# A decoder layer on one core: x and context handed over with columns first, ternary weights' sources in blocks, values stored through ScalarE's queue

## The chip, the cores and the metric

The kernel runs on 1 core of one Trainium2 chip. The metric is the device time of one execution in microseconds (us), lower is better. Before the change it is 1646.01 us, the median of 3 runs (1645.82 to 1647.03).

## The reference, cut to what matters

Batch B = 2, sequence S = 2048, width 512, 16 heads, all float32. Three blocks, each followed by a residual and a layer norm:

```python
paths = sigmoid(x @ Wp + bp)                      # 16 heads x depth 5
sim   = cumprod(pq * pk + (1 - pq) * (1 - pk)).sum(-1) / 5   # causal mask
x = layernorm(x + softmax(sim) @ (x @ Wv) @ Wo)              # tree attention
q, k, v = x @ Wq + bq, ctx @ Wk + bk, ctx @ Wv + bv          # ctx has 77 rows
x = layernorm(x + (softmax(mask(q k^T / sqrt(32))) @ v) @ Wo + bo)
w_tern = clip(round(w / mean(abs(w))), -1, 1) * mean(abs(w)) # gate, up, down
x = layernorm(x + bitlinear(silu(bitlinear(x, w_gate)) * bitlinear(x, w_up), w_down))
```

## The kernel before

Every engine runs its own written-out instruction stream; the streams meet through semaphores, and each of the four stages is a block that begins only when all engines have ended the block before. The stages are features and values (`features_and_values`), tree attention, cross attention (with the weights' preparation between its jobs), and the feed-forward.

**Features and values.** The 4096 rows of x go through in 8 chunks of 512 rows, each in NT = 4 tiles of 128. TensorE first turns a tile (`turn(g)`, 4 transposes against the identity into a PSUM bank), ScalarE copies it out (`keep_xT`, L380), and then TensorE multiplies it by the joint weights of values and features, 512 + 80 columns in two halves of 296 (`project(g)`, L332). In this stage the profile shows each such float32 matmul as two. ScalarE keeps the first 296 columns (`keep_v`, L388), VectorE the rest (`keep_vz`, L435 and L436). PSUM has two places for a projected tile, so `project(g)` waits until tile g - 2 has been kept. After the four tiles of a chunk ScalarE takes a tanh (L393), VectorE makes 32 features for each head (`products`, `features`, L443 to L455), and SyncE (SP), whose queue issues every DMA of this kernel, turns the features with four DMA transposes (L478), waits until they have landed, stores them (`feat_d`, L483) and stores the chunk's values (`store_v`, L285, 4 DMAs of 256 KB). From chunk 5 on SP also loads keys, queries and values of the first item of tree attention (`load_item`, L501 to L505, 7 DMAs, 1.25 MB), one set to a chunk and two in the last. At the end TensorE turns the context (L342) and makes the keys (L352) and values (L362) of cross attention.

**Cross attention** runs down one list of jobs (`course`), which every engine reads in the same order, taking the jobs that are its own; 6 of its 8 units of 512 rows take the same pattern (`phase(u)`). Between them stand groups of weight jobs (WEIGHTS). The three feed-forward weights are fetched twice, in 8 parts of 128 x 1024: once for the sum of magnitudes ("sum"), once to be rounded ("ternary"). After the 8 sums of a weight, "partial" stores one number for each partition in DRAM (`totals_d`, L1107), "spread" loads all 128 of them to every partition (`all_totals`, L1113), and "total" lets VectorE make the mean and its inverse (L1311 to L1314). A source in DRAM is read in pieces of 128 floats, rows on partitions; after rounding, a DMA transpose (L1119) brings each part into the layout that the feed-forward reads, `core.ternaryT`.

## Time and profile before

| | |
|---|---|
| median of 3 runs | 1646.01 us |
| profiled execution, its own time | 1643.03 us |
| its span, first to last instruction | 1641.2 us |
| TensorE busy | 1540.2 us, 94% of the span |
| VectorE busy | 1331.1 us, 81% |
| ScalarE busy | 970.5 us, 59% |
| GpSimd busy | 261.6 us, 16% |
| mean granted TensorE clock | 0.981 |
| DMA, all queues | 198.50 MB, mean 121 GB/s |

The span is what the profiler saw of one execution; its own time is 1.8 us more. Busy shares are means over four stages with different limits, so a stage's own rows say more than the table.

### The profile page before, as it was taken

To read this page: it belongs to the slowest core of one execution; us is meant where nothing else is said; L and a number is where in the kernel's file an instruction comes from. 1 tells how busy PE (TensorE), PEld (TensorE's weight loads), DVE (VectorE), ACT (ScalarE), POOL (GpSimd) and SP (SyncE) were. 2 spreads that over 40 slices of the span, in tenths; PEclk is the share of its full clock that TensorE was granted. 3 is DMA by queue.
4 is the path that set the end of the run, shared out by engine and by line. 5 is a ranking of instruction groups with operands and counts; after the bars stand their busy time and mean duration, and the time that the engine had idled before them with its cause. 6 is when DMAs were issued, how large, how long until landed. Compare 5 with 4: busy or idle time off the path is not lost. (4 is left out here: it accounts for less than half of the span.)

```text
span 1641.2 us, 37996 instructions
## 1 busy us (share of the span) xinstructions
PE 1540.2 (94%) x15800; PEld 819.2 (50%) x15800; DVE 1331.1 (81%) x1488; ACT 970.5 (59%) x1140; POOL 261.6 (16%) x277
## 2 busy tenths in 40 slices
PE   8999799999999999996999999989999699999997
PEld 6777344445444444442555555545555244444443
DVE  2566599999999999996587887777877699999995
ACT  2222699999999999991443553445534354444452
POOL 0000000000000000000232132222232034444444
PEclk9999899999999999998999999999999899999999
DMA  6999924425163552501646366375410344444442
GB/s 203 243 240 228 229 55 106 101 65 122 41 141 73 146 111 56 137 24 57 165 134 175 102 170 174 84 157 156 125 40 1 114 105 116 115 115 115 113 108 74
DMA packets 319806, 198.50 MB, mean 121 GB/s; under 512 B 160011, under 2 KB 283275, under 8 KB 319653
## 3 DMA queue, kind: packets, MB, share of 16 engines
q1 hardware_dynamic: 319653, 196.28, 47.0%
q8 instruction: 118, 1.93, 0.5%
q14 instruction: 35, 0.29, 0.1%
HBM read 118.11 MB, written 42.47 MB: 98 GB/s over the span
## 5 line engine op out<-in xcount | busy, mean ns | idle before, releaser
L762 ACT ACTIVATE probs<-psum 128x1024 f32<-128x1024 f32 (+1 forms) x576 | 524.5, 1001 | 51.8 <-PE psum L696 24.1
L804 DVE TENSOR_TENSOR sums<-sums,probs 128x2048 f32<-128x2048 f32 (+2 forms) x224 | 414.5, 1850 | 20.8 <-ACT probs L762 0.9
L692 PE MATMUL psum<-queryT,keyT 128*32 128x512 f16 (+3 forms) x5120 | 335.5, 349 | 10.3 <-ACTq L42 9.8
L708 PE MATMUL psum<-probs,value 128*32 128x512 f32 (+3 forms) x2560 | 296.8, 530 | 15.4 <-ACT numer L767 13.7
L692 PEld LDWEIGHTS psum<-queryT,keyT 128*32 128x32 f16 x5120 | 156.0, 97 | 208.7 <-issue 123.2
L1518 PE MATMUL psum<-ternaryT,xqT 128*128 128x512 bf16 x1024 | 227.7, 381 | 15.4 <-DMA xqT<-xq 12.6
L1549 ACT ACTIVATE hid<-psum,undo 128x512 f32<-128x512 f32 x128 | 87.4, 684 | 156.6 <-PE psum L1518 156.6
L1518 PEld LDWEIGHTS psum<-ternaryT,xqT 128*128 128x128 bf16 x1024 | 100.3, 98 | 138.5 <-DMA xqT<-xq 13.4
L1260 POOL TENSOR_TENSOR rstd<-moments,eps 128x4 f32<-128x4 f32 x16 | 3.2, 198 | 880.8 <-DVE moments L1334 880.8
L332 PE MATMUL psum<-w_vz,xT 128*128 128x296 f32 x512 | 134.9, 418 | 0.0
L1179 PE MATMUL psum<-resT,xw_q 128*128 128x512 f32 x256 | 117.0, 612 | 12.7 <-ACT qT L1238 12.0
L1526 PE MATMUL psum<-ternaryT,hqT 128*128 128x512 bf16 x512 | 117.4, 383 | 4.1 <-DMA hqT<-hq 4.1
L1145 PE MATMUL psum<-xw_o,cT 128*128 128x512 f32 x256 | 119.4, 610 | 0.7 <-ACT cT L1242 0.7
L1145 PE MATMUL psum<-xw_o,tree_ctxT 128*128 128x512 f32 x256 | 117.0, 608 | 2.3 <-PEq L550 2.3
L804 DVE TENSOR_TENSOR sums<-probs 128x2048 f32<-128x2048 f32 (+1 forms) x48 | 105.6, 2199 | 10.8 <-ACT probs L762 10.7
L332 PEld LDWEIGHTS psum<-w_vz,xT 128*128 128x128 f32 x512 | 96.3, 193 | 27.5 <-issue 1.4
L708 PEld LDWEIGHTS psum<-probs,value 128*32 128x32 f32 x2560 | 77.5, 110 | 62.1 <-ACT probs L762 25.0
L1643 DVE SCALAR_TENSOR_TENSOR hid<-psum,undo,hid 128x512 f32<-128x512 f32 x128 | 95.4, 745 | 15.8 <-PE psum L1518 12.4
L1274 POOL TENSOR_TENSOR soft<-soft,inv 128x1232 f32<-128x1232 f32 x32 | 72.6, 2269 | 219.9 <-DVE inv L1369 219.9
L696 PE MATMUL psum<-identity,causal 128*32 128x128 f16 x2048 | 103.9, 221 | 0.0
L1211 ACT ACTIVATE soft<-soft 128x1232 f32<-128x1232 f32 x32 | 39.3, 1229 | 107.8 <-DVE soft L1362 107.8
L1240 ACT ACTIVATE softT<-psum 77x2048 f32<-77x2048 f32 x32 | 59.7, 1867 | 67.3 <-PE psum L1189 67.3
(110 smaller groups left out, 1898.7 us busy)
## 6 DMA issues: line engine op xcount, KB each, us to landing
keyT<-feat_d SPq DMA_DIRECT2D x128, 128.0 KB, 3.0
queryT<-feat_d SPq DMA_DIRECT2D x64, 256.0 KB, 4.6
v_d<-vs SPq DMA_DIRECT2D x32, 256.0 KB, 5.0
feat_d<-featT SPq DMA_DIRECT2D x8, 1024.0 KB, 4.5
value<-v_d SPq DMA_DIRECT2D x32, 256.0 KB, 5.7
ctxT_d<-numer SPq DMA_DIRECT2D x32, 256.0 KB
tree_ctxT<-ctxT_d SPq DMA_DIRECT2D x8, 1024.0 KB, 6.0
tree_inverse<-inverse_d SPq DMA_DIRECT2D x32, 256.0 KB, 8.2
```

Source lines behind the costliest of these rows:

```text
L332: last = nc.tensor.matmul(bank[VZ[g % 2][half]][:, 0:HALF], xT[k % 2][:, t, d, :], w_vz[:, d, half * HALF:(half + 1) * HALF], start=(d == ...
L692: last = nc.tensor.matmul(to[k:k + 32, bank, at:at + CH - q0], keyT[:, kt // NT, h, keys:keys + 32], queryT[:, qc, h, q0:CH], start=True, ...
L696: last = nc.tensor.matmul(to[k:k + 32, bank, at:at + P], core.causal[:, k:k + 32], core.identity16[:], start=False, stop=True)
L708: last = nc.tensor.matmul(psum[32 * h:32 * h + 32, NUM, q0:CH], value[:, kt // NT, kt % NT, 32 * h:32 * h + 32], probs[n % RING][:, h, q0:CH],
L762: nc.scalar.activation(into, heads, ACT.Exp, scale=1.0 / DEPTH).then_inc(exped.sem, 1)
L804: nc.vector.tensor_tensor(into[:, :, q0:CH], other[:, :, q0:CH], tile[:, :, q0:CH], ALU.add)\
L1145: last = nc.tensor.matmul(out, of[:, d, t * P:(t + 1) * P], w[:, d, :], start=(d == 0), stop=(d == ND - 1))
L1179: last = nc.tensor.matmul(bank(k), wq[:, d, t * P:(t + 1) * P], xT[:, d, :], start=(d == 0), stop=(d == ND - 1))
L1518: last = nc.tensor.matmul(psum[:, banks[c % len(banks)], :], xqT[n % 2][:, d, :], w[:, d, c * CH:(c + 1) * CH], start=(d == 0), stop=(d == ...
L1526: last = nc.tensor.matmul(psum[:, DOWN[n % 2], :], hqT[n % 2][:, c, :], downT[:, c, :], start=(c == 0), stop=(c == NI - 1))
L1549: nc.scalar.activation(hid[n % 2][:, c * CH:(c + 1) * CH], psum[:, GATE[c % 2], :], ACT.Silu, scale=undo[n % U][:, 0:1]).then_inc(silu_don ...
L1643: nc.vector.scalar_tensor_tensor(out=part, in0=psum[:, UP[c], :], scalar=undo[n % U][:, 1:2], in1=part, op0=ALU.mult, op1=ALU.mult).then_i ...
```

## The change

Four edits. The host hands over x also as `x_turned` [512, 4096] and the context as `ctx_turned` [512, 154], in place of the context's rows; x itself is still read by cross attention. The features stage loads x with columns on partitions, into three buffers instead of two, and has no `turn`, no `keep_xT` and no turning of the context. `store_v` moves from SP's stream to ScalarE's, behind the next chunk's first tile; the last chunk's stands at the head of SP's stream in tree attention. The three weights come as [128, 8192] in the order in which `core.ternaryT` is laid out; a fetch is one DMA with 4 KB on each partition, and the rounded part is written to `core.ternaryT` by ScalarE itself, without a transpose and without a wait for one.

```diff
 def first_loads(sp):
     for t in range(NT):
-        sp.dma_start(xs[0][:, t], rows_of(0)[:, t]).then_inc(tile_loaded[t], 16)
+        cols = slice(t * P, (t + 1) * P)
+        sp.dma_start(xT[0][:, :, cols], columns_of(0)[:, :, cols]).then_inc(tile_loaded[t], 16)
...
 load_x(1)
+load_x(2)
 load_kv()
-for k in range(CHUNKS):
+for k in range(1, CHUNKS):
     if k + 2 < CHUNKS:
-        sp.wait_ge(x_turned, NT * (k + 1))
+        sp.wait_ge(vz_made, NT * k)
         load_x(k + 2)
...
-    if k:
-        sp.wait_ge(split, k)
-        sp.sem_inc(turning, 1)
-        store_features(core, sp, k - 1)
-    store_v(k)
+    sp.wait_ge(split, k)
+    sp.sem_inc(turning, 1)
+    store_features(core, sp, k - 1)
...
-turn(0)
 for g in range(TILES):
-    k, t = divmod(g, NT)
-    if g + 1 < TILES:
-        turn(g + 1)
     project(g)
...
-keep_xT(0)
 for g in range(TILES):
     k, t = divmod(g, NT)
-    if g + 1 < TILES:
-        keep_xT(g + 1)
     keep_v(g)
-    if t == 3:
+    if t == NT - 1:
         tanh(k)
+    if t == 0 and k:
+        act.wait_ge(v_kept, NT * k)
+        act.wait_ge(z_kept, NT * k)
+        store_v(core, act, k - 1)
...
+            store_v(core, sp, B * QC - 1)      # tree attention, SP
             sp.wait_ge(core.split, B * QC)
...
 elif kind == "fetch":                          # cross attention, SP
-    w, loads = weights[n], fetch_loads(job)
-    for part in range(loads):
...
+    first = s * BLOCKS * P
+    sp.dma_start(natural[s % 2][:], weights[n][:, first:first + BLOCKS * P])\
+      .then_inc(natural_loaded[s % 2].sem, 16)
...
-elif kind == "ternary":
-    n, s = job[1:]
-    ternary_made.wait(sp, k, job)
-    first = s * BLOCKS * P
-    sp.dma_start_transpose(core.ternaryT[:, n, first:first + BLOCKS * P].rearrange(
-        "p (c r) -> p c r", r=P), ternary[s % 2][:]).then_inc(ternary_turned[s % 2].sem, 16)
...
-    nc.scalar.activation(ternary[s % 2][:], natural[s % 2][:], ACT.Sign,
+    first = s * BLOCKS * P
+    nc.scalar.activation(core.ternaryT[:, n, first:first + BLOCKS * P], natural[s % 2][:], ACT.Sign,
```

SP's stream in the features stage, chunk 6 (semaphores in brackets are those that the instruction waits for). Before:

```order
L478 DMA_TRANSPOSE featT<-parts 128x8x128 [waits features_split,features_stored1]
L478 DMA_TRANSPOSE featT<-parts 128x8x128 x3
L483 DMA feat_d<-featT 128x8x512 [waits features_turned1]
L285 DMA v_d<-vs 128x4x128 [waits z_kept,v_kept]
L285 DMA v_d<-vs 128x4x128 x3
L501 DMA keyT<-feat_d 32x4x512 [waits features_stored0,v_stored0]
```

After, at the same place:

```order
L442 DMA_TRANSPOSE featT<-parts 128x8x128 [waits features_split,features_stored1]
L442 DMA_TRANSPOSE featT<-parts 128x8x128 x3
L447 DMA feat_d<-featT 128x8x512 [waits features_turned1]
L465 DMA keyT<-feat_d 32x4x512 [waits features_stored0,v_stored0]
```

The four value stores are gone from between the feature store and the next loads. They stand in ScalarE's stream, here those of the second chunk:

```order
L349 ACTIVATE vs<-psum 128x296 [waits v_stored0,vz_made]
L433 DMA v_d<-vs 128x4x128 [waits z_kept,v_kept]
L433 DMA v_d<-vs 128x4x128 x3
```

What is queued behind them there is the drain of the chunk's second tile (`keep_v`). The third place is SP's stream in cross attention, around "partial" and "spread" of the third weight, in the fifth unit. Before:

```order
L1130 DMA x_d<-res 128x4x512
L1119 DMA_TRANSPOSE ternaryT<-ternary 128x8x128
L1102 DMA natural<-in_L_ffn_w_up 128x8x128
L1107 DMA totals_d<-row_total 128x1
L1119 DMA_TRANSPOSE ternaryT<-ternary 128x8x128
L1102 DMA natural<-in_L_ffn_w_up 128x8x128
L1113 DMA all_totals<-totals_d 128x128
```

After:

```order
L1078 DMA x_d<-res 128x4x512
L1057 DMA natural<-in_L_ffn_w_up 128x1024
L1061 DMA totals_d<-row_total 128x1
L1057 DMA natural<-in_L_ffn_w_up 128x1024
L1067 DMA all_totals<-totals_d 128x128
```

The two transposes that stood ahead of `totals_d` and of `all_totals` are gone.

## Rows read from the trace of the kernel before

**Rows 1.** Stretches: length, busy us of each engine (count), granted clock, DMA share, GB/s

```profile
6.15:152.80 146.65, 144.95 (x640) 111.90 (x641) 76.02 (x124) 35.81 (x71) 0.00 (x0) 1.00 0.87 229
152.80:175.90 23.10, 12.01 (x57) 7.07 (x55) 10.49 (x12) 3.46 (x12) 0.00 (x0) 0.90 1.03 233
755.00:1285.00 530.00, 490.30 (x3456) 276.17 (x3456) 389.24 (x519) 230.39 (x256) 128.01 (x72) 0.97 0.46 122
```

**Rows 2.** Timeline of TensorE, features stage: start us, us, instruction [idle before]

```profile
9.85 6.36 PE L332 MATMUL psum<-w_vz,xT 128*128 128x296 f32 x16
16.05 0.60 PE L317 MATMUL psum<-identity,xs 128*128 128x128 f32 x4
16.48 4.15 PE L332 MATMUL psum<-w_vz,xT 128*128 128x296 f32 x16
20.47 0.60 PE L317 MATMUL psum<-identity,xs 128*128 128x128 f32 x4
...
144.83 8.14 PE L332 MATMUL psum<-w_vz,xT 128*128 128x296 f32 x32
...
154.82 4.44 PE L352 MATMUL psum<-ctx_turned,xw_o 128*128 128x154 f32 x32 [1.31 <-ACT ctx_turned L398]
...
175.94 0.62 PE L692 MATMUL psum<-queryT,keyT 128*32 128x512 f16 x4 [9.82 <-ACTq L42]
```

**Rows 3.** Timeline of VectorE, last chunk of the features stage

```profile
153.01 0.38 DVE L435 COPY vs<-psum 128x216 f32<-128x216 f32 x1 [3.46 <-PE psum L332]
...
160.70 2.29 DVE L455 TENSOR_TENSOR parts<-feat,parts 128x2048 f16<-128x2048 f32 x1
...
166.16 0.69 DVE L470 TENSOR_TENSOR xvalue<-psum,bv_all 77x512 f32<-77x512 f32 x1 [2.57 <-PE psum L362]
```

**Rows 4.** Timeline of SP's queue: start us, us of issuing, DMAs

```profile
30.13 2.30 SPq L285 DMA_DIRECT2D v_d<-vs  x4
...
150.35 2.90 SPq L501 DMA_DIRECT2D keyT<-feat_d  x4
...
159.22 8.65 SPq L478 DMA_TRANSPOSE featT<-parts  x4
169.72 0.39 SPq L483 DMA_DIRECT2D feat_d<-featT  x1
170.22 4.65 SPq L285 DMA_DIRECT2D v_d<-vs  x4
175.50 6.57 SPq L478 DMA_TRANSPOSE featT<-parts  x4
```

**Rows 5.** Stretches of the features stage with few kinds of DMA, columns as in rows 1

```profile
29.90:38.70 8.80, 8.80 (x42) 6.81 (x41) 7.63 (x12) 2.33 (x6) 0.00 (x0) 1.00 0.44 119
38.70:48.90 10.20, 10.20 (x47) 7.91 (x46) 3.67 (x10) 3.07 (x7) 0.00 (x0) 1.00 0.83 206
49.00:56.40 7.40, 7.40 (x36) 5.76 (x35) 6.86 (x8) 1.34 (x3) 0.00 (x0) 1.00 0.91 272
```

**Rows 6.** Timeline of TensorE, the fourth query of units and the stop between

```profile
968.48 3.67 PE L1179 MATMUL psum<-resT,xw_q 128*128 128x512 f32 x8 [2.05 <-ACT qT L1238]
1030.07 5.37 PE L1179 MATMUL psum<-resT,xw_q 128*128 128x512 f32 x8 [2.05 <-ACT qT L1238]
...
1081.72 3.68 PE L1175 MATMUL psum<-identity,res 128*128 128x128 f32 x16 [5.75 <-DVE res L1346]
...
1100.78 3.67 PE L1179 MATMUL psum<-resT,xw_q 128*128 128x512 f32 x8 [1.74 <-ACT qT L1238]
```

**Rows 7.** Timeline of SP's queue and of VectorE at that stop

```profile
1058.45 0.38 SPq L1130 DMA_DIRECT2D x_d<-res  x1
...
1062.11 0.69 SPq L1107 DMA_DIRECT2D totals_d<-row_total  x1
...
1072.66 0.34 SPq L1113 DMA_DIRECT2D all_totals<-totals_d  x1
...
1078.74 0.28 DVE L1311 TENSOR_REDUCE mean<-all_totals 128x1 f32<-128x128 f32 x1 [8.19 <-DMA all_totals<-totals_d]
```

More of the change, by code:

```diff
@@ L221, in features_and_values @@
         coeff = sb("coeff", [P, NF])
-        xs = [sb(f"xs{n}", [P, NT, D]) for n in range(2)]
-        xT = [sb(f"xT{n}", [P, NT, ND, P]) for n in range(2)]
+        xT = [sb(f"xT{n}", [P, ND, CH]) for n in range(3)]
         vs, featT = core.vs, core.featT
@@ L313, in turn @@
                 else:
-                    pe.wait_ge(x_loaded[k % 2], 16 * ((k + 1) // 2))
-                after(pe, xT_kept, g - 1)
-                for d in range(ND):
-                    last = nc.tensor.transpose(bank[TURN[g % 2]][:, d * P:(d + 1) * P],
-                                               xs[k % 2][:, t, d * P:(d + 1) * P], core.identity[:])
-                last.then_inc(x_turned, 1)
-            def project(g):
-                k, t = divmod(g, NT)
-                pe.wait_ge(xT_kept, g + 1)
+                    pe.wait_ge(x_loaded[k % 3], 16 * (k // 3 + (k % 3 > 0)))
                 after(pe, v_kept, g - 1)
@@ L338, in context_keys @@
                 pe.wait_ge(ctx_loaded, 16)
-                pe.wait_ge(xT_kept, TILES)
-                for b in range(B):
-                    for d in range(ND):
-                        last = nc.tensor.transpose(bank[TURN[b]][:, d * S2:(d + 1) * S2], cs[:, b, d * P:(d + 1) * P],
-                                                   core.identity[0:S2, 0:S2])
-                last.then_inc(kv_turned, 1)
                 pe.wait_ge(k_loaded, 32)
@@ L929, in cross_attention @@
         natural = [sb(f"natural{n}", [P, BLOCKS * P]) for n in range(2)]
-        ternary = [sb(f"ternary{n}", [P, BLOCKS * P], BF16) for n in range(2)]
         row_sums = [sb(f"row_sums{n}", [P, PARTS]) for n in range(len(weights))]
@@ L1050, in cross_attention @@
         ternary_made = Signal(sem("ternary_made"), kinds("ternary"), course)
-        ternary_turned = [Signal(sem(f"ternary_turned{n}"), lambda job, n=n: 16 if job[0] == "ternary"
-                                 and job[2] % 2 == n else 0, course) for n in range(2)]
         dve_chain, pool_chain = sem("x_dve_chain"), sem("x_pool_chain")
@@ L1134, in _ @@
                 take(k, job)
-            for turned in ternary_turned:
-                sp.wait_ge(turned.sem, 16 * PARTS // 2 * len(weights))
         @block.tensor
@@ L1701, with turned, in_blocks @@
     from concourse.bass_utils import run_bass_kernel_spmd
+    def turned(a):
+        return a.reshape(-1, a.shape[-1]).T
+    def in_blocks(w):
+        wt = w.T
+        return wt.reshape(-1, P, wt.shape[1]).transpose(1, 0, 2).reshape(P, -1)
+    laid = dict(inputs)
+    laid["x_turned"] = turned(inputs["x"])
+    laid["ctx_turned"] = turned(inputs["ctx_1024"])
+    for name in ("L0_ffn_w_gate", "L0_ffn_w_up", "L0_ffn_w_down"):
+        laid[name] = in_blocks(inputs[name])
     nc = bacc.Bacc("TRN2", target_bir_lowering=False, num_devices=1)
```

72 lines of the change are left out of this document (22 added, 50 removed).

## The prediction, made before the changed kernel was run

> **What bounds the kernel now.** I read the stretches of the four stages first, then the timeline at each stage's joint, because a block starts when the last engine has left the one before. In the features stage TensorE is busy 144.95 of the first 146.65 us [rows 1]: it sets the pace of the tiles. From the end of one tile's turning to the next is 20.47 - 16.05 = 4.42 us, of which 3.99 us (16.48 to 20.47) are the projection and 0.43 us the turning [rows 2]. At the stage's end the picture changes: TensorE is busy 12.01 of 23.10 us [rows 1], VectorE's last instruction starts at 166.16 and ends at 166.85 [rows 3], and the first scores of tree attention start only at 175.94, after 9.82 us of idle [rows 2]. What comes last there is SP: it issues the loads of two sets from 150.35, the transposes of chunk 6 from 159.22 to 167.87, their store at 169.72 and the values of the last chunk from 170.22 to 174.87, and it is in the next block at 175.50 [rows 4], 0.44 us ahead of the first scores. So two things bound the stage: TensorE up to 153, SP's queue to the end.
>
> Tree attention keeps TensorE, VectorE and ScalarE all nearly full and is not touched, nor is the feed-forward. In cross attention TensorE is busy 490.30 of 530.00 us [rows 1]. Its regular unit lasts 1030.07 - 968.48 = 61.59 us; the next one lasts 1100.78 - 1030.07 = 70.71 us [rows 6]. In it VectorE stands 8.19 us for the DMA that brings `all_totals` [rows 7], so the layer norm behind it is late and TensorE stops 5.75 us for its output [rows 6].
>
> **The change, step by step.**
>
> *Start.* Before, the first projection starts at 9.85, after two turnings, and the second at 16.48 [rows 2]. Now the first needs no turning and can start when the block opens at 6.15 [rows 1] and x and weights are there. I take 6.4 for its start and 7 us for it, against 6.2 us before (9.85 to 16.05), since more of it now lies in the slow beginning of the clock: in that projection 16 matmuls take 6.36 us, later 4.15 [rows 2]. The second then starts at about 13.4, 3.1 us earlier. Bounds: 2 us (all data late) to 4 us.
>
> *No turning.* From the second projection on, 30 turnings fall away on TensorE: 30 x 0.43 = 12.9 us. ScalarE's copies go too, on an engine that is busy 35.81 of 146.65 us [rows 1]: worth nothing, TensorE covers them. VectorE needs, from the first copy of a chunk's last tile (153.01) to its last feature instruction (160.70 + 2.29 = 162.99), 10.0 us, and 0.65 more for the tile that it keeps in between; it must have kept the chunk's second tile before the fourth is projected, 12.0 us after the last tile of the chunk before. That leaves some 0.7 us, so it stays off the path, narrowly. TensorE thus ends its tiles 16.0 us earlier, at 153.0 - 16.0 = 137.0.
>
> *Context.* The turning of the context goes, so the keys' matmuls follow at once, and not 1.9 us after the tiles' end (152.97 to 154.82) [rows 2]. VectorE's last instruction ends 166.85 - 16.0 - 1.9 = 148.95.
>
> *SP's queue.* Features of chunk 6 are ready 10.7 us after that chunk's last tile, at 137.0 - 16.0 + 10.7 = 131.7. Before, from 150.35 to the block's end SP had 8.87 us of two load sets, 8.65 us of transposes, 1.85 us until they had landed, 0.4 us for their store, and 4.65 us of values [rows 4]. Now chunk 5's features are ready at 115.7; 8.65 + 1.85 + 0.4 us later, at 126.6, they are stored; two load sets end at 135.5, and chunk 6's transposes, landing and store at 146.4. If the values on the other queue slow the transposes by part of their own 3.9 us (below), it is 149. VectorE and SP come out almost together; I take 149.5 for the first scores, against 175.94. **That is 26.4 us.** Bounds 149 and 160 (below).
>
> *ScalarE issues the values.* Four issues held SP 2.30 us with an idle queue and 4.65 with a full one [rows 4]; nothing shows ScalarE's own queue. Behind them stands the drain of the chunk's second tile, which TensorE needs 8.0 us (two projections) after the first tile was ready. With 0.4 us for the first drain the hold may last 7.5 us. I take 3 to 5 us, hidden by that slack; the upper end is the last rival.
>
> *Head of tree attention.* SP now has the last values there, up to 4.65 us ahead of the transposes, none of which the first item reads. No more than that is late: its weights and first numerator stores, which have two buffers. I take zero. The idle of 9.82 us goes, and with it the slow matmuls: 4 took 0.62 us there. ScalarE soon sets the pace, so I put 0.7 us (bounds 0 and 2).
>
> *Cross attention.* In the late unit `totals_d` goes out at 1062.11 behind a store of 1 MB (1058.45), a transpose and a fetch in 512-byte pieces; a further transpose and fetch follow, and SP sends `all_totals` at 1072.66, 10.5 us after `totals_d` [rows 7]. Now `totals_d` has only the store and one fetch in 4 KB pieces ahead of it and goes out about 1059.4. The store and the fetch are 1.5 MB; at the 272 GB/s of the stretch of plain stores [rows 5] they are through by 1064.2. The next fetch waits for ScalarE's rounding, some 6 us in; then the spread goes out around 1065.4 and is there by 1071.5, with the 6.1 us that it took (1072.66 to 1078.74), or earlier. VectorE wants it at 1078.74 - 8.19 = 1070.55, and the stop of 5.75 us is covered. The late unit is 9.12 us longer than its neighbour; 1.70 us of that are its first query (5.37 against 3.67 us [rows 6]), a matter of the granted clock that the change doesn't address. **I take 7.4 us**, bounds 0 (the spread still late) and 9.1. The other fetches and transposes are hidden: the DMA share of the stage is 0.46 [rows 1], and in the regular unit TensorE stops only for the query, behind ScalarE's exponentials.
>
> *Sum:* 26.4 + 0.7 + 7.4 = 34.5 us. The profiled execution's own 1643.03 becomes 1608.5; the median of the runs is 3.0 us above it, so 1646.0 becomes **1611.5**.
>
> **Rivals.**
>
> *The DMA engines are the bound of the features stage (1621).* Their share is 0.87 over the tiles and 1.03 behind them [rows 1]. Up to 169.7 they count 0.87 x 146.65 + 1.03 x 16.9 = 145 us; if this can't be packed closer, and 7 us at the start stay empty for want of features, SP's end comes at 6.15 + 145 + 7 = 158, tree attention starts 17 us earlier and not 26.4: 1611.5 + 9.4 = 1621. Against it: values alone cost 0.44 x 8.8 = 3.9 us, x and transposes 0.83 x 10.2 = 8.5, feature store with values 0.91 x 7.4 = 6.7 [rows 5], 15.2 us a chunk where a chunk now lasts 16.0; only the load sets go beyond, and a share of 1.03 shows that the count runs over. The Trainium skill says, in "DMA: Bandwidth & Descriptors", section "Issuing engines are not separate DMA queues", that DMAs of several engines share the same 16 DMA engines and interleave, and that a second issuer saves only issue time. By that rule alone the values' move would be worth SP's 4.6 us an issue and no bandwidth, which is this rival if the engines are full. No row here has two queues at once. 18 in 100.
>
> *The spread stays late (1619).* If `totals_d`, a transfer of 4-byte pieces, is slow by itself and not for what is ahead of it, the 7.4 us stay: 1618.9. For it: it took up to 10.5 us. Against it: what was ahead of it were 1.75 MB. 12 in 100; with the first rival too (1628) 3 in 100.
>
> *ScalarE's queue stalls the projections (slower).* If four issues hold ScalarE for h us, each of 7 chunks is late by h - 7.5. To eat the whole gain it takes 34.5 / 7 = 4.9 more: from h = 12.4 us on the kernel is slower, at h = 15 it is 52 - 34.5 = 18 us slower, 1664. The dearest row is 4.65 us, on a full queue. 2 in 100.
>
> *It doesn't do what it says (about 1646):* SP finds another last wait, for instance a load of columns that is far slower than a load of rows. An x load has about two chunks, 32 us, to land. The same skill page, section "Latency and other measured facts", measured rates halved from 207 to 103 GB/s where rows lie 4 MiB apart. By 103 GB/s 1 MB would take 10 us; the rows here lie 16 KB apart and the sum stays. 2 in 100.
>
> **How the numbers follow.** The forecast itself (1605 to 1617) gets 63 in 100, its width from the clock (1.7 us in a unit either way), the start and SP's end. The range 1605 to 1625 adds most of the first two rivals and leaves out some 12 in 100. This kernel's runs can tell 0.2% (3.3 us) from no change. Faster by more: 0.96; within: 0.02; slower: 0.02.
>
> **What would show it.** In the profile after, the timeline of TensorE has tiles every 3.99 us without L317's transposes, and the last near 137. First scores of tree attention at 149 to 151, with less than 2 us of idle ahead; at 158 or more it is the first rival. ScalarE's issues of values hold it under 7.5 us, and no projection waits for a drain. In cross attention no unit longer than 62 to 64 us, and VectorE's wait for `all_totals` under 1 us. The prediction is wrong if SP ends far behind VectorE, if VectorE's 0.7 us of slack is not there (each chunk then loses what is missing, 8 times), or if the slow clock appears at new places.

## The result, and the profile after

The changed kernel takes 1630.64 us, the median of 4 runs (1625.13 to 1632.89), beside 1645.91 us of the kernel before (1642.67 to 1647.03). The ratio is 0.9905, with a 95% interval of 0.9877 to 0.9934. The gain is 15.3 us where 34.5 were forecast, and the time lies above the forecast range. A later series of the same kernel (changed_again, below) gave 1622.34 us beside 1641.49, 19.2 us less: still above 1611.5 by 11 us, though inside the range.

The profiled execution took 1632.89 us, with a span of 1631.1 at a mean granted clock of 0.974, where the kernel before had 0.981. Its stretches, with the columns of [rows 1] (tiles, the end of the stage, cross attention):

```profile
8.36:137.60 129.24, 129.04 (x512) 98.32 (x513) 76.09 (x124) 17.54 (x39) 0.00 (x0) 1.00 0.96 245
137.60:163.15 25.55, 11.25 (x49) 6.42 (x47) 10.48 (x12) 2.83 (x10) 0.00 (x0) 0.77 1.00 207
742.00:1272.00 530.00, 494.78 (x3456) 277.52 (x3456) 387.81 (x517) 230.51 (x256) 128.12 (x72) 0.96 0.38 109
```

The tiles last 129.24 us instead of 146.65, but the piece behind them has grown from 23.10 to 25.55. The DMA share over the tiles rose from 0.87 to 0.96. TensorE's timeline, to be laid beside [rows 2]:

```profile
8.55 129.23 PE L310 MATMUL psum<-w_vz,xT 128*128 128x296 f32 x512 [8.55 <-PEq L158]
137.62 4.36 PE L323 MATMUL psum<-ctx_turned,xw_o 128*128 128x154 f32 x32
...
163.21 0.62 PE L657 MATMUL psum<-queryT,keyT 128*32 128x512 f16 x4 [14.36 <-ACTq L42]
```

One group of 512 matmuls without a gap ends at 137.78. But the first scores come at 163.21, after 14.36 us of idle. VectorE is not what they wait for. Its last instruction, beside [rows 3]:

```profile
148.89 0.69 DVE L427 TENSOR_TENSOR xvalue<-psum,bv_all 77x512 f32<-77x512 f32 x1 [0.49 <-PE psum L333]
```

SP's queue is what ends last, beside [rows 4]:

```profile
84.55 6.78 SPq L442 DMA_TRANSPOSE featT<-parts  x4
...
103.07 13.20 SPq L442 DMA_TRANSPOSE featT<-parts  x4
...
125.10 13.09 SPq L442 DMA_TRANSPOSE featT<-parts  x4
140.27 0.39 SPq L447 DMA_DIRECT2D feat_d<-featT  x1
...
150.23 9.68 SPq L442 DMA_TRANSPOSE featT<-parts  x4
161.74 0.39 SPq L447 DMA_DIRECT2D feat_d<-featT  x1
162.67 4.64 SPq L433 DMA_DIRECT2D v_d<-vs  x4
```

The four transposes of a chunk hold SP 6.78 us as long as no loads of tree attention run (chunk 3), then 13.20 and 13.09 (chunks 4 and 5), and 9.68 for chunk 6, where 8.65 was taken for each. VectorE had chunk 5's features ready at 116.35 and all of chunk 6's at 130.01 + 2.29 = 132.3; SP comes to them only at 125.10 and 150.23. Two stretches of 10 us, same columns as above:

```profile
130.00:140.00 10.00, 10.00 (x51) 8.17 (x50) 4.80 (x11) 1.59 (x5) 0.00 (x0) 1.00 1.02 200
...
150.00:160.00 10.00, 0.00 (x0) 0.00 (x0) 0.00 (x0) 0.00 (x0) 0.00 (x0) 0.57 1.17 223
```

From 150 to 160 no engine computes, and the DMA engines show a busy share of 1.17. TensorE's granted clock also falls in this idle, to 0.57.

Cross attention, TensorE beside [rows 6], then SP and VectorE beside [rows 7]:

```profile
955.46 3.67 PE L1125 MATMUL psum<-resT,xw_q 128*128 128x512 f32 x8 [2.05 <-ACT qT L1182]
1017.05 5.37 PE L1125 MATMUL psum<-resT,xw_q 128*128 128x512 f32 x8 [2.05 <-ACT qT L1182]
1066.24 3.56 PE L1121 MATMUL psum<-identity,res 128*128 128x128 f32 x16 [3.29 <-DVE res L1290]
1085.19 3.67 PE L1125 MATMUL psum<-resT,xw_q 128*128 128x512 f32 x8 [2.05 <-ACT qT L1182]
```

```profile
1045.43 0.40 SPq L1078 DMA_DIRECT2D x_d<-res  x1
1045.87 0.50 SPq L1057 DMA_DIRECT2D natural<-in_L_ffn_w_up  x1
1046.42 1.03 SPq L1061 DMA_DIRECT2D totals_d<-row_total  x1
...
1057.63 0.33 SPq L1067 DMA_DIRECT2D all_totals<-totals_d  x1
...
1063.26 0.29 DVE L1255 TENSOR_REDUCE mean<-all_totals 128x1 f32<-128x128 f32 x1 [5.73 <-DMA all_totals<-totals_d]
```

The regular unit is still 1017.05 - 955.46 = 61.59 us, the late one 1085.19 - 1017.05 = 68.14 where it was 70.71. `totals_d` goes out 1.0 us behind the 1 MB store, as planned; yet SP still stands 11.2 us until it has landed (1046.42 to 1057.63), where it was 10.5. The profile's list of DMA issues has it as a row of its own (KB, median us from issue to landing; of 1044 to 1058):

```profile
natural<-in_L_ffn_w_up SPq DMA_DIRECT2D x2, 512.0 KB, 9.2
...
totals_d<-row_total SPq DMA_DIRECT2D x1, 0.5 KB, 11.2
```

The store of 1 MB ahead of it took 4.9 us and had landed by 1050.3, so `totals_d` travels 7.3 us more behind it. The same store is made once for each weight; the median of its three landings is lower:

```profile
totals_d<-row_total SPq DMA_DIRECT2D x3, 0.5 KB, 7.9
```

The first two, issued at 828.83 and 900.88, both took 7.9 us; while the first travelled the DMA share was 0.02.

### The profile page after: what moved, and what is told of

The parts are those of the page before. It is cut to its first block and busy times, and to the rows that moved or that the text cites. A ratio compares the mean times of both kernels' runs of the same rounds, so it can differ in the third digit from the quotient of the medians.

```text
span 1631.1 us, 37594 instructions
## 1 busy us (share of the span) xinstructions
PE 1528.2 (94%) x15664; PEld 806.6 (49%) x15664; DVE 1331.6 (82%) x1488; ACT 952.0 (58%) x1106; POOL 261.9 (16%) x277
## 5 line engine op out<-in xcount | busy, mean ns | idle before, releaser
L673 PE MATMUL psum<-probs,value 128*32 128x512 f32 (+3 forms) x2560 | 296.6, 530 | 15.5 <-ACT numer L732 13.4
L1462 PEld LDWEIGHTS psum<-ternaryT,xqT 128*128 128x128 bf16 x1024 | 100.5, 98 | 138.7 <-DMA xqT<-xq 13.4
L310 PE MATMUL psum<-w_vz,xT 128*128 128x296 f32 x512 | 129.2, 416 | 8.6 <-PEq L158 8.6
L1125 PE MATMUL psum<-resT,xw_q 128*128 128x512 f32 x256 | 118.7, 619 | 13.0 <-ACT qT L1182 12.3
L769 DVE TENSOR_TENSOR sums<-probs 128x2048 f32<-128x2048 f32 (+1 forms) x48 | 105.6, 2200 | 10.5 <-ACT probs L727 10.4
L1587 DVE SCALAR_TENSOR_TENSOR hid<-psum,undo,hid 128x512 f32<-128x512 f32 x128 | 95.5, 746 | 16.0 <-PE psum L1462 12.7
## 6 DMA issues: line engine op xcount, KB each, us to landing
x_in<-in_x SPq DMA_DIRECT2D x8, 1024.0 KB, 12.2
```

The lines of the kernel that those rows point to most:

```text
L310: last = nc.tensor.matmul(bank[VZ[g % 2][half]][:, 0:HALF], xT[k % 3][:, d, t * P:(t + 1) * P], w_vz[:, d, half * HALF:(half + 1) * HALF], ...
L673: last = nc.tensor.matmul(psum[32 * h:32 * h + 32, NUM, q0:CH], value[:, kt // NT, kt % NT, 32 * h:32 * h + 32], probs[n % RING][:, h, q0:CH],
L769: nc.vector.tensor_tensor(into[:, :, q0:CH], other[:, :, q0:CH], tile[:, :, q0:CH], ALU.add)\
L1125: last = nc.tensor.matmul(bank(k), wq[:, d, t * P:(t + 1) * P], xT[:, d, :], start=(d == 0), stop=(d == ND - 1))
L1462: last = nc.tensor.matmul(psum[:, banks[c % len(banks)], :], xqT[n % 2][:, d, :], w[:, d, c * CH:(c + 1) * CH], start=(d == 0), stop=(d == ...
L1587: nc.vector.scalar_tensor_tensor(out=part, in0=psum[:, UP[c], :], scalar=undo[n % U][:, 1:2], in1=part, op0=ALU.mult, op1=ALU.mult).then_i ...
```

## The experiments

Fifteen runs follow: thirteen variants, and the changed kernel and tail_moved a second time. Each ratio is to the kernel before on the same chip, with the 95% interval; extra_dma, partial_on_act and totals_in_512 have a single execution each, so for them only the trace is read.

**Which half of the change gives what.** The changed features stage with the old way of handing over the weights, the old features stage with the weights in blocks, and the changed kernel with the values' stores back in SP's queue:

```diff
# values_on_sp, features stage
 for k in range(1, CHUNKS):                     # SP
...
     store_features(core, sp, k - 1)
+    values(k)
...
-                if t == 0 and k:               # ScalarE
-                    act.wait_ge(v_kept, NT * k)
-                    act.wait_ge(z_kept, NT * k)
-                    store_v(core, act, k - 1)
```

> The changed kernel with the weights' part as it was before (natural sources, DMA transposes of the ternary parts). Only the features stage differs from the kernel before. If the two parts simply add, first scores of tree attention at 163 us as in the changed kernel, 13 us less than before in the profiled execution up to cross attention, and the late unit of cross attention again some 70 us long: 1645.9 - 13 = 1633. If the weights' part gained more than the late unit shows, the time is nearer to 1640.

> The kernel before with only the weights' part changed. First scores at 176 us as before. By the changed kernel's trace the late unit falls from 70.7 to some 68 us and nothing else moves: 2.6 us less, 1643, hard to tell from no change. If the layout were worth the 7.4 us of the prediction: 1638.5.

> The changed kernel with the value stores back in SP's stream, behind each feature store; x still comes turned. Theory A, the DMA engines are full from about 95 us on: the move of the stores freed no bandwidth, so the first scores come later than 163 us by the last chunk's four issues alone, 4 to 6 us: 167 to 169, about 1635. Theory B, SP's stream was the limit and the move gave back 4.6 us in each of the last chunks: 175 us or later, 1643 or more. Theory C, the two queues side by side slow each other: then the stores on one queue make the first scores as early as 163 or earlier.

features_only: 1630.79 us beside 1640.57, ratio 0.9938 [0.9915, 0.9961], first scores at 162.77. blocks_only: 1640.05 us, 0.9999 [0.9980, 1.0017], first scores at 176.39, TensorE's stop at the turn of the units 3.46 us, VectorE's wait for `all_totals` 5.9. The features stage is thus all that can be measured of the parts; what the blocks take off the wait (8.19 to 5.9 us) and the stop (5.75 to 3.46) is 2.3 us at one place and is lost in the spread of runs. The parts, 9.8 and 0.5 us, do not add up to the 15.3 and 19.2 us of the whole, and 13 were expected of the first. One series of features_only alone spreads over 13.4 us and the intervals overlap, so whether the parts help each other stays open.

values_on_sp: 1635.85 us, 0.9971 [0.9949, 0.9993], first scores at 171.78. So the move to ScalarE's queue is worth 8.6 us at the joint between this execution and the changed kernel's first one, 14.1 against its second (changed_again). The 171.78 lies between what theory A (167 to 169) and theory B (175 or later) expected: each holds in part. SP's queue shows the other side of that: each set of values holds SP 4.6 us, but the transposes, with no second queue beside them, take 9.72 us for chunk 4 and 6.53 for chunk 5, and not 13.20 and 13.09 (chunk 6's, behind two sets of loads, 11.39):

```profile
119.33 4.58 SPq L436 DMA_DIRECT2D v_d<-vs  x4
...
129.99 6.53 SPq L445 DMA_TRANSPOSE featT<-parts  x4
```

**Is the features stage's end SP's and the DMA engines'?** tail_moved puts the transposes and the store of chunk 6 behind the block's end; the first item of tree attention reads none of them. extra_dma adds four copies of 1 MB within DRAM, issued by GpSimd, one in each of chunks 4 to 7; no other engine waits for them, and GpSimd itself only at the block's end.

```diff
# tail_moved: features stage, then the head of tree attention, SP
-    sp.wait_ge(split, k)
-    sp.sem_inc(turning, 1)
-    store_features(core, sp, k - 1)
+    if k < CHUNKS - 1:
+        sp.wait_ge(split, k)
+        sp.sem_inc(turning, 1)
+        store_features(core, sp, k - 1)
...
+            sp.wait_ge(core.split, B * QC - 1)
+            sp.sem_inc(core.turning, 1)
+            store_features(core, sp, B * QC - 2)
             store_v(core, sp, B * QC - 1)
# extra_dma: GpSimd, features stage
+            for n, k in enumerate(range(4, 8)):
+                pool.wait_ge(vz_made, NT * k + 1)
+                pool.dma_start(extra_d[n], columns_of(n)).then_inc(extra_stored, 16)
+            pool.wait_ge(extra_stored, 64)
```

> The changed kernel, but the transposes and the store of chunk 6's features stand behind the block's end, in tree attention, ahead of the last values. Nothing that the first item of tree attention reads depends on them. In the changed kernel SP comes to them at 150.2 us and they hold the block's end to 162.1. Every theory of why they are slow there expects the first scores at 150 to 151, if the block waits for nothing else: 12 us less, 1618 to 1620. If SP's late start in tree attention (its first numerator store 12 us later) costs something, part of the 12 us comes back in the first item, which was 5 us at most for each later store: 1620 to 1630.

> The changed kernel with four extra copies of 1 MB, DRAM to DRAM, issued by GpSimd during chunks 4 to 7 of the features stage; nothing reads them. Theory A, the 16 DMA engines are full there: the transposes on SP's queue are held longer and the first scores come later by the engines' time for 4 MB, 3 to 4 us each, at 173 to 180 instead of 163. Theory B, SP's own stream or the transposes' own latency is the limit and the engines have room: first scores within 2 us of 163.

tail_moved takes 1617.28 us (1616.33 to 1619.28), ratio 0.9863 [0.9847, 0.9879]. TensorE's timeline:

```profile
150.47 0.40 PE L661 MATMUL psum<-queryT,keyT 128*32 128x512 f16 x4 [1.64 <-ACTq L42]
```

and its SP's queue:

```profile
125.07 12.31 SPq L443 DMA_TRANSPOSE featT<-parts  x4
...
150.05 9.67 SPq L443 DMA_TRANSPOSE featT<-parts  x4
```

VectorE ends at 149.6, the first scores start at 150.47 and with a matmul group of 0.40 us instead of 0.62, since the idle is gone. The transposes are as slow as before, only nobody waits for them. So first scores at 150.5, 1 us behind the forecast of 149.5, can be had: 12.7 us earlier than in the changed kernel's first execution, 7.2 than in its second, by taking work out from ahead of the block's end.

extra_dma was run once, 1642.65 us, with the first scores at 175.37:

```profile
107.97 21.47 SPq L452 DMA_TRANSPOSE featT<-parts  x4
...
133.79 12.12 PE L320 MATMUL psum<-w_vz,xT 128*128 128x296 f32 x48
...
175.37 0.62 PE L667 MATMUL psum<-queryT,keyT 128*32 128x512 f16 x4 [18.39 <-ACTq L42]
```

The four copies were issued at 79.9, 96.1, 112.1 and 134.3 us, and the last had landed by 143.1, long before the block's end. Against the changed kernel's first execution that end is 12.2 us later (17.7 against the second), 3.0 or 4.4 us for each MB where 3 to 4 were expected, but not evenly. The store of chunk 3's features is 3.2 us late (97.84 instead of 94.67), that of chunk 4's 13.8 us (132.85 instead of 119.07), those of chunks 5 and 6 12.4 and 12.2: the first three copies make all of it, and the fourth costs nothing. The transposes of chunk 4 take 21.47 us.

The tiles also end 8 us later, at 133.79 + 12.12 = 145.9, and for a reason that the prediction has among its rivals: the four value issues at 111.86 hold ScalarE 11.91 us, and TensorE then stops 4.60 us, about the 4.4 by which the hold exceeds the 7.5 us of slack.

What the two runs show is that the joint waits for SP's queue, and that more DMA traffic beside SP's transposes holds that queue longer, as the first rival said. No run adds bytes without a further queue, so how much of the stretching is the bytes and how much the number of queues was not separated.

**Why is the totals' store slow?** partial_on_act issues it from ScalarE's queue, where nothing is ahead of it. totals_in_512 stores a constant tile of 128 rows of 512 bytes in place of the 128 totals of 4 bytes (128 times the bytes). That kernel makes its scales from the constant and not from the weights, so its result is not the reference's; it is there for its timing alone.

```diff
# partial_on_act: cross attention
-                elif kind == "partial":        # SP
+                elif kind == "partial":        # ScalarE
                     partial_made.wait(act, k, job)
-                    sp.dma_start(totals_d[job[1]].rearrange("(p a) -> p a", a=1), row_total[:])
+                    act.dma_start(totals_d[job[1]].rearrange("(p a) -> p a", a=1), row_total[:])
# totals_in_512: cross attention, SP
-                    sp.dma_start(totals_d[job[1]].rearrange("(p a) -> p a", a=1), row_total[:])
+                    sp.dma_start(totals_d[job[1]], core.ones[:])
```

> The changed kernel with the store of the 128 row totals issued by ScalarE, on its own queue, instead of SP behind 1.5 MB of other DMAs. If the 11.2 us to its landing are what is ahead of it on SP's queue (4.6 us of data) plus a slow transfer of its own, it now lands some 6.6 us after its issue and SP sends the spread 4 us earlier: VectorE's wait falls from 5.7 to under 2 us and TensorE's stop is gone or under 1 us. If the engines, not the queue, hold it, it still takes 10 us or more and the stop stays at 3 us.

> The changed kernel, but what is stored to totals_d at each partial is a constant tile of 128 x 512 bytes (64 KB) and not the 128 row totals of 4 bytes; the spread reads its first row, so the weights' scales are not the reference's. Count and place of all DMAs are as in the changed kernel. If the 4-byte pieces are what takes 11.2 us there, the spread now goes out some 6 us after the store instead of 11.2, and VectorE waits for it less than 2 us. If the store is late because of what is ahead of it or because the round trip through DRAM takes so long, it stays at 10 to 11 us and the wait at 5 to 6 us.

partial_on_act, one run of 1634.99 us: `totals_d` issued by ScalarE at 1044.35, the load at 1055.70, still 11.3 us.

Now the 1 MB store suffers that SP issues at the same moment (1044.28): it takes 13.4 us to land where it had 4.9, VectorE waits 10.17 us for it and TensorE stops 7.84. A queue of its own doesn't help, and here the small pieces slow the large ones.

totals_in_512, one run of 1618.91 us:

```profile
1044.97 1.03 SPq L1061 DMA_DIRECT2D totals_d<-ones  x1
...
1050.74 0.38 SPq L1067 DMA_DIRECT2D all_totals<-totals_d  x1
```

```profile
1015.59 5.37 PE L1125 MATMUL psum<-resT,xw_q 128*128 128x512 f32 x8 [2.05 <-ACT qT L1182]
1078.87 3.67 PE L1125 MATMUL psum<-resT,xw_q 128*128 128x512 f32 x8 [2.05 <-ACT qT L1182]
```

The load goes out 5.8 us after the store and not 11.2, VectorE doesn't wait, TensorE doesn't stop, and the unit is 63.28 us: the regular 61.59 and the 1.70 of its slow query. The two fetches of 512 KB beside it land after 5.0 us (median) instead of 9.2. That is the second rival of the prediction, for the greater part: the store is slow for its 4-byte pieces. The traffic around it counts too. Over the three weights it takes 7.9, 7.9 and 11.2 us in the changed kernel and 1.5, 3.7 and 5.4 here, so of the 11.2 us in the late unit some 7.9 are what it takes alone and 3.3 come with the traffic there (an estimate from these rows).

**Getting rid of the store.** Four kernels make the sum over partitions by a matmul with ones instead of the way through DRAM, with the result in a bank of the round robin (total_by_matmul, tail_and_total) or in the bank of the value products (total_bank4, tail_total_bank4); two of them with tail_moved's edit.

```diff
-                    later += [("partial", n), ("spread", n), ("total", n)]
+                    later += [("partial", n), ("total", n)]
...
+                    nc.tensor.matmul(bank(k)[:, 0:1], core.ones[:], row_total[:], start=True,
+                                     stop=True).then_inc(made.sem, 1)
```

> The changed kernel, but a weight's 128 row totals are summed over partitions by one matmul against ones, into a PSUM bank, and not by a store of 4-byte pieces and a load to every partition. No part of the result changes. If the stop of TensorE in the late unit (3.3 us in the changed kernel) is the round trip through DRAM and nothing else, VectorE waits for no totals, no unit is longer than 61.6 us plus the slow-clock 1.7, and the kernel is 3 to 5 us faster than the changed one: 1626. If the stop has another cause (the residual's store, ScalarE's rounding), the late unit stays at 66.4 us without the slow clock.

> Both: chunk 6's transposes behind the block's end and the totals by a matmul. If the two gains add: 12.8 us from the first, 3 to 5 us from the second, some 17 us faster than the changed kernel, ratio to the kernel before 0.983 to 0.984. First scores at 150.5, no unit of cross attention over 63.3 us. A smaller sum would mean that the slow clock takes part of it back.

> As total_by_matmul, but the matmul of the totals writes the bank of the value products and not one of the three that go round. There the round-robin bank made TensorE wait 3.6 us for a place held until the residual's store had landed. If that is so, the stop goes without another in its place: the late unit lasts 61.6 to 62 us plus 1.7 for each slow query, 4.5 us less than in the changed kernel. If the stop sits in the stage's DMA whatever the bank, the unit stays at 65 us or more.

> Chunk 6's transposes behind the block's end and the totals by a matmul into the value products' bank. If both gains stand and add: 12.8 us and 4.5 us below the changed kernel, 17 us, a ratio to the kernel before of 0.980 to 0.983. First scores at 150 to 152, no unit over 62 us plus the slow clock.

| | us | ratio, 95% | first scores | late unit |
|---|---|---|---|---|
| total_by_matmul | 1628.72 | 0.9918 [0.9896, 0.9941] | 156.92 | 67.25 |
| tail_and_total | 1619.09 | 0.9853 [0.9832, 0.9875] | 152.01 | 67.25 |
| total_bank4 | 1631.09 | 0.9936 [0.9914, 0.9957] | 163.02 | 68.2 |
| tail_total_bank4 | 1624.86 | 0.9904 [0.9876, 0.9931] | 151.45 | 68.3 |

All four were expected to lose the stop and to be 3 to 5 us faster by it. They missed that. None of them is clearly faster than its counterpart with the store. The wait for `all_totals` is gone, but a stop of TensorE stays, at another place, here in total_by_matmul:

```profile
1044.82 5.37 PE L1077 MATMUL psum<-xw_o,tree_ctxT 128*128 128x512 f32 x8 [3.62 <-DVE res L1265]
```

VectorE waits some 3.4 us for the store of `x_d` in the changed kernel and in these four (2.99 in the kernel before); with one more job in the round robin of banks TensorE now needs the bank that VectorE has not emptied yet. In the bank of the value products it is these that wait, 2.97 us, until VectorE has read the total. In total_by_matmul the stop of 3.62 us and the group behind it, 5.37 us where such a group takes 3.60 to 3.70, make 5.3 of the 5.7 us over the regular unit. For the bank of the value products this was not taken apart, nor why total_bank4 and tail_total_bank4 come out above the others.

**How much is the spread of executions?** total_by_matmul has the changed kernel's features stage word for word and yet began tree attention at 156.92. So the changed kernel was run again, unchanged.

> The changed kernel once more, to see by how much the end of its features stage moves from one profiled execution to the next and to have it on the chip of the others: first scores were at 163.2 us there and at 156.9 in a kernel whose features stage is the same. If the DMA engines being full makes that end uncertain, it lies anywhere from 155 to 165; if it is fixed by the order of work, at 163.

1622.34 us (1617.08 to 1628.77), 0.9894 [0.9861, 0.9927]. SP's queue of its profiled execution:

```profile
92.63 0.37 SPq L447 DMA_DIRECT2D feat_d<-featT  x1
...
101.22 10.51 SPq L442 DMA_TRANSPOSE featT<-parts  x4
...
121.84 10.16 SPq L442 DMA_TRANSPOSE featT<-parts  x4
```

The same instructions take 10.51 and 10.16 us instead of 13.20 and 13.09, and the first scores are at 157.71. Laid side by side, the profiled executions fall into two groups. Eight have the changed kernel's features stage unchanged. Three of them have their first scores at 156.92 to 157.75 (total_by_matmul, changed_again, late_total), five at 162.77 to 163.80 (features_only, total_bank4, the first of the changed kernel, partial_on_act, totals_in_512), on the same chip in part. The groups part at 94 us. In the changed kernel's second execution SP's store of chunk 3's features goes out at 92.63 (above), ahead of ScalarE's issues of chunk 4's values, which begin at 94.03. In its first execution the values come first:

```profile
94.03 2.91 ACTq L433 DMA_DIRECT2D v_d<-vs  x4
```

```profile
94.67 0.37 SPq L447 DMA_DIRECT2D feat_d<-featT  x1
```

With the five kernels that have tail_moved's edit, whose stage is the same up to there, these are 13 executions. In nine the values come first, by 0.5 to 0.7 us, and chunk 4's transposes take 12.45 to 13.74 us; in four the store comes first, by 1.1 to 1.6 us, and they take 9.99 to 10.84. So this joint is not a few us uncertain at random: it has two courses, according to which of two queues comes first. That is read from the traces; no run forces the order.

Times follow in part. The series whose joint VectorE sets (with tail_moved's edit) ran within 2.3 to 7.1 us, the others with the changed features stage within 6.1 to 13.4.

**Does order turn the slow store into the stop, and do both causes add up?** late_total leaves the store as slow as it is and lets VectorE come to the totals one weight group later. tail_late_total has that and tail_moved's edit; tail_moved_again is its neighbour on the same chip.

```diff
-                    later += [("partial", n), ("spread", n), ("total", n)]
+                    later += [("partial", n), ("spread", n), None, ("total", n)]
```

> The changed kernel with one edit in cross attention: the job that reads all_totals back and makes the reciprocal from it is put one weight group later, behind the spread's store, so that nothing is queued on VectorE behind a wait for the 4-byte store while it travels. The store itself stays as slow as it is (11.2 us from issue to the issue of the load). Theory (VectorE's place in order turns the slow store into the late unit): VectorE's wait for all_totals falls from 5.7 us to under 1 us, TensorE's stop at the turn of the units (3.3 us) goes, the fourth unit takes 61.6 us and what the slow clock adds (1.7), and the time is 4 to 5 us under changed. Rival (the stop is the clock's or the queue's, not VectorE's order): the late unit stays at 66 us or more net and the time is the changed kernel's.

> Both edits together: chunk 6's transposes and store of features behind the block's end, as in tail_moved, and the reading of all_totals one weight group later, as in late_total. Theory (the two causes are separate and add up): first scores at 150 to 151 us as in tail_moved, late unit 61.6 and 1.7 us, so 4 to 5 us under tail_moved, 1612 to 1614 us, which is within 3 us of the forecast of 1611.5. Rival (the gain at one place is given back at the other, as total_by_matmul did with tail_moved): the time is that of tail_moved, 1617 to 1619 us.

> The kernel of tail_moved once more, unchanged, on the same chip as tail_late_total, so that the two can be compared within one call: 1616 to 1619 us, first scores at 150 to 151 us, and the stop at the turn of the units with VectorE's wait for all_totals as before (5 to 6 us).

late_total: 1621.94 us, 0.9894 [0.9874, 0.9914]. TensorE, SP and VectorE around the late unit:

```profile
1013.60 3.67 PE L1125 MATMUL psum<-resT,xw_q 128*128 128x512 f32 x8 [2.05 <-ACT qT L1182]
1060.29 0.63 PE L1121 MATMUL psum<-identity,res 128*128 128x128 f32 x4 [1.02 <-ACT resT L1179]
...
1076.59 3.67 PE L1125 MATMUL psum<-resT,xw_q 128*128 128x512 f32 x8 [1.97 <-ACT qT L1182]
```

```profile
1041.28 1.04 SPq L1061 DMA_DIRECT2D totals_d<-row_total  x1
...
1053.17 0.33 SPq L1067 DMA_DIRECT2D all_totals<-totals_d  x1
...
1059.03 0.29 DVE L1255 TENSOR_REDUCE mean<-all_totals 128x1 f32<-128x128 f32 x1 [1.28 <-DMA all_totals<-totals_d]
```

The store takes 11.9 us to the load, even longer, but VectorE waits 1.28 us, no stop for `res` is left, and the unit is 62.99 us. In the changed kernel it was 68.14 with the slow query, 66.4 without it, so 3.4 us are the edit's. The unit was expected at 61.6 and 1.7 for the slow clock, and that the sum comes out is luck: its query ran at the full clock (3.67 us), and the 1.4 us over 61.59 are what is left of the stop, 1.02 of them for `resT`. Against changed_again, which ran on another chip, the total shows no gain that can be told (1621.94 and 1622.34). The first scores are the same (157.75 and 157.71); in the profiled executions the gain in the unit is more than lost in the closing of cross attention, 116.1 us here and 111.0 there, of which more below.

tail_late_total: 1613.20 us (1609.97 to 1617.10), 0.9835 [0.9813, 0.9858], first scores at 151.62, late unit 1070.81 - 1007.59 = 63.22 us. tail_moved_again on the same chip: 1617.31 us (1613.25 to 1618.34), 0.9864 [0.9848, 0.9881]. The second edit gives 4.1 us by the medians, as expected, though the two intervals still overlap. The first one's worth can be read on the same chip three times, with and without it: 8.7 us (late_total and tail_late_total), 9.6 (total_by_matmul and tail_and_total) and 6.2 (the two with the bank of the value products), and in the first two pairs the intervals are apart. tail_late_total is the fastest kernel of the study: 26.9 us below the kernel before on its chip, and some 9 us below the better series of the changed one.

## Why the prediction was wrong, step by step

The profiled executions can be compared term by term. The forecast for this execution was 1608.5, it took 1632.89: 24.4 us are to be found. They are 13.7 at the first joint (163.21 against 149.5), 0.5 at the head of tree attention, 4.8 in the late unit (2.6 had, 7.4 forecast), 5.0 in the closing of cross attention, and 0.5 in the feed-forward.

**Start: right in its sum, for another reason.** The block opens at 8.36, not 6.15: SP is held longer ahead of it, 2.16 us instead of 1.70 by the last three loads of the first x and 2.04 instead of 0.43 by the bias (`bp_all`) behind them. But the first projection starts at 8.55 with no wait and 7 us were not needed for it: the 32 projections take 129.23 us where 32 x 3.99 is 127.7, so the slow beginning costs 1.5 us. The last tile ends at 137.8, forecast 137.0.

**No turning, VectorE's slack, the context: right.** No gap in 512 matmuls. VectorE ends at 149.58, forecast 148.95.

**SP's queue: wrong, and the dearest step.** It said that chunk 5's features are stored at 126.6, and that chunk 6's transposes, landing and store end at "146.4", or "149" if the values slow them. The store of chunk 5 is at 140.27, 13.7 us late. Two things were wrong.

The smaller one is order. The sum lets SP begin chunk 5's transposes when their features are ready, at 115.7 (measured 116.35). But chunk 4's transposes and store and the first load set stand ahead of them in SP's stream. With the prediction's own 10.9 us for each chunk's transposes, landing and store, begun at the measured 103.07, and the measured 5.6 and 9.6 us between them, SP would be through at 151.0 and not at 146.4 (an estimate from these rows), 1.4 us behind VectorE.

The larger one is duration: the other 11.1 us, up to 162.1. The sum took 8.65 us for the transposes, a duration from a time in which SP alone issued. With the values on a second queue beside them they hold SP 13.20 and 13.09 us. What took its place is the first rival, "the DMA engines are the bound of the features stage" with its 158: that is the time of three of the eight executions, and the other five, the changed kernel's first among them, are 5 to 6 us beyond it. Two arguments against that rival were unsound. Pricing the kinds of DMA apart gave 15.2 us a chunk; it named the load sets as going beyond that and gave them no price, and they run in just the chunks that count. And that a share of 1.03 "shows that the count runs over" was taken as room. The count does run over, but that says nothing of room: the share is 1.17 from 150 to 160 in the changed kernel, where the transposes take 9.68 us, and 1.18 from 159 to 168 in the kernel before, where they take 8.65.

The rule of the Trainium skill that was quoted beside it ("DMA: Bandwidth & Descriptors", section "Issuing engines are not separate DMA queues") held in this trace: the second issuer saved SP's 4.6 us a set, and the transposes grew from 9.72 and 6.53 to 13.20 and 13.09 us in return (10.51 and 10.16 in changed_again). What was gained at the end against values_on_sp, 8.6 us, is the last chunk's values (4.64 us), which now stand behind the joint, and a feature store that starts 3.9 us earlier (161.74 instead of 165.60).

**ScalarE issues the values: right.** The four issues held it 2.55 to 5.45 us, and no projection waited. With the copies of extra_dma beside them the hold grew to 11.91 us and one projection did wait, so the 7.5 us of slack that the third rival worked with were right.

```profile
78.08 5.45 ACTq L433 DMA_DIRECT2D v_d<-vs  x4
83.57 0.42 ACT L349 ACTIVATE vs<-psum 128x296 f32<-128x296 f32 x1 [5.13 <-issue]
```

The dearest is shown: the drain behind it is late, its tile's successor is not.

**Head of tree attention (0.7 us): not there.** The idle has grown from 9.82 to 14.36 us, so the slow first matmuls stayed. Even where it went (tail_moved, 0.40 us a group) the items took no less time: from first scores to cross attention 580.3 us before, 580.07 after, 581.16 in tail_moved. In the first 50 us of it TensorE is busy 44.5 us in tail_moved, at the full clock, and 46.9 in 49 us before, at 0.94; ScalarE 43.4 and 43.8. TensorE thus does not set the pace there; that ScalarE does, as the prediction had it, is likely and not shown.

**Cross attention (7.4 us): wrong in its cause.** "The store and the fetch are 1.5 MB ... through by 1064.2" took `totals_d` for late because of the bytes ahead of it, and let it land with them. The transpose ahead of it is gone and the 1 MB store has landed at 1050.3, and it still takes 11.2 us, until 1057.6, of which some 7.9 are its own. The second rival, "the spread stays late", was right in its mechanism; its price was too high, since 2.6 us of the term came anyway, from the earlier issue. The Trainium skill gives, in "DMA: Bandwidth & Descriptors", section "Specifications", 512 bytes as the least transfer for full rate and a read-modify-write below it. The trace agrees in kind (landed after 11.2 us with 4-byte pieces and after 5.4 with 512-byte ones, at the same place). late_total shows the other half: the price is VectorE's place in order, not the store's length.

**What was not in the forecast: 5.0 us of clock.** From the sixth unit's query (1162.37 before, 1146.77 after) to the same matmul group in the closing TensorE took 112.67 and 117.67 us. The granted clock of the stretch is lower. The unit and the closing in the changed kernel, then in the kernel before (length, busy us of each engine, granted clock, DMA share, GB/s):

```profile
1144.00:1210.00 66.00, 63.36 (x413) 35.17 (x412) 50.89 (x65) 30.10 (x32) 16.03 (x9) 0.97 0.12 39
1210.00:1280.00 70.00, 53.21 (x491) 31.61 (x489) 43.59 (x66) 21.77 (x21) 14.02 (x11) 0.84 0.12 40
```

```profile
1160.00:1220.00 60.00, 57.37 (x391) 31.69 (x390) 47.94 (x64) 28.35 (x29) 15.18 (x9) 1.00 0.26 67
1220.00:1291.00 71.00, 53.82 (x510) 32.91 (x508) 46.38 (x67) 23.48 (x22) 14.83 (x12) 0.90 0.12 40
```

The change does not bring it about. Over all 17 profiled executions this stretch takes 111.0 us in six (changed_again, blocks_only and tail_late_total among them), 112.5 to 112.7 in four (the kernel before is one), 114.3 to 116.1 in four and 117.7 to 117.8 in three (features_only and total_bank4 beside the changed kernel's first). A forecast of one execution can't have it. Executions of the changed kernel with a mean clock of 0.981 and 0.982 took 1617.08 to 1625.13 us, those at 0.974 to 0.976 1623.65 to 1632.89. What decides it stays open.

**What the two causes account for.** With both answered, by edits that the prediction did not have, the gain is 26.9 us of the 34.5. In its profiled execution the first scores are 24.3 us earlier than before and the late unit 7.5 us shorter (1.7 of it a query at the full clock), 31.8 us together, and the forecast had 33.8 for these two. Of those 31.8 us the span shows 28.3; the rest are pieces of 1.5 to 1.7 us, tree attention among them, the size of one query at the slow clock, and all of them were left open.

## What to carry to other kernels

When a change lets the compute run faster through a stage whose DMA share is already near 0.9, count the bytes and transposes up to the last wait first: the issuing duration of a DMA read from a trace holds only for the load that the engines had there, and a second queue makes it longer. At a block's end ask which of the transfers the next block needs, and put the others behind it; that was worth 6 to 10 us here. Where a stage's end hangs on two queues, look at several executions before you call its time one number. A small store in 4-byte pieces was slow even with idle DMA engines (7.9 us), so let nothing wait for it in order: have the engine that needs it come later. A PSUM matmul in its place only moved the stop.

## What was not expected of the hardware

- A store of 128 pieces of 4 bytes landed after 7.9 us with nearly nothing beside it (changed kernel, at 828.83, DMA share 0.02) and after 10.5 to 12.3 us behind 1.5 MB of other traffic, on SP's queue or on ScalarE's. A store of 128 pieces of 512 bytes at the same places landed after 1.5 and 5.4 us. Issued together with a 1 MB store, the 4-byte one raised that store's landing from 4.9 to 13.4 us.
- Four DMA transposes of the same shape held their queue between 5.47 and 21.47 us, by what else the DMA engines had. For the same program at the same place it was 10.51 us in one execution and 13.20 in another, and over 13 executions either 9.99 to 10.84 or 12.45 to 13.74.
- The busy share of the DMA engines says little of how long a DMA takes: four transposes took 8.65 us at a share of 1.18 and 226 GB/s (kernel before, 159 to 168), and 9.68 at 1.17 and 223 GB/s (changed kernel, 150 to 160). Behind the 1 MB store the share was 0.86 at 85 GB/s (1050 to 1058), while the 4-byte pieces travelled.
